# Windowed attention and feed-forward on eight cores: parts of steps 2, 6 and 7 in another order

## The chip, the cores and the metric

The kernel runs on all 8 cores of one Trainium2 chip. Each core has the engines TensorE (PE), VectorE (DVE), ScalarE (ACT), GpSimd (POOL) and SyncE (SP), which run their own instruction streams in order and wait for each other by semaphores. Each core takes 2 of 16 batches and does the same work on them; nothing is exchanged between cores. The time is that of the slowest core, in microseconds (us); three runs are taken and their median is quoted.

## What is computed

```python
# x, ctx: (16, 256, 256) f32; seen by the attention as 16 heads of 16
def attention(q, k, v, W, b):              # called with (layernorm(x), ctx, ctx)
    scores = einsum("bhqd,bhkd->bhqk", q, k) / 4
    scores = where(|q position - k position| > 64, -inf, scores)
    y = einsum("bhqk,bhkd->bhqd", softmax(scores), v)
    return y @ W.T + b
def ffn(x, wg, wu, wd):                    # integer weights / 127, hidden size 768
    return (silu(x @ wg.T) * (x @ wu.T)) @ wd.T
x = x + attention(layernorm(x), ctx, ctx, W, b)
out = x + ffn(layernorm(x), wg, wu, wd)
```

## The kernel before

A core's 512 rows are four tiles of 128 (two for each batch). The 16 heads of each of the two batches are taken in groups of four heads, so there are G = 8 groups, 0 to 3 of batch 0 and 4 to 7 of batch 1. PE's order is written out by hand in a loop over steps k = 0 to 7 (line 804) and a straight part behind it (line 829). The pieces of a step are small functions, and the code names the index of the group with each:

- turn_parts(g) transposes the split f16 parts of the normed x and of ctx for group g into PSUM (line 601); DVE or ACT copies them to `stack` (stacking, line 431).
- scores(g) computes the scores of group g with the queries on the partitions (lines 622 to 642), only to get maxima: max_inner(g) and max_outer(g) on DVE (lines 442 and 438) write the negative maxima to `neg`.
- neg_turn(g) transposes those maxima (lines 668 and 669); it waits for both maxima and, for g of 3 and more, for the copy of the heads of group g - 3 (line 665). neg_copy(g) on DVE (line 447) takes them to `negT`.
- scoresT(g, j) computes the scores again with the keys on the partitions, for the pair j of heads of the group (j = 0, 1), with the maxima added by a small matmul (line 693) ahead of the products (line 697). Head n's bank is one of three, so it waits until the exponential of head n - 3 is done (line 692).
- exps on ACT (line 331) takes the exponential of each head's bank; ACT's order in step g is heads_copy(g - 2), then the four exponentials of group g. mask on POOL (line 274) sets what lies outside the window to zero. In the last group masksT(n) instead adds a mask in PSUM ahead of the scores (line 677).
- sum_heads(g) multiplies the probabilities with the values and a column of ones (line 717), which gives the weighted sums and the divisors; it has waits of its own on lines 705 to 712. heads_copy on ACT (line 335) takes them to `heads`.
- heads_turn(i) transposes the sums of tile i back (line 732) into a PSUM bank, divide(i) on DVE (lines 454 and 456) divides them into `y`, y_turn(i) transposes y (line 738), yT_copy (line 499 for batch 0) copies it, and project(i) multiplies with the projection (line 752). Tiles 0 and 1 (batch 0) share one PSUM bank for heads_turn and y_turn: heads_turn(1) waits for divide(0), and y_turn for both divisions.

Before the change PE's order in a step is: scores(k), sum_heads(k - 3), scoresT(k - 1, 0), turn_parts(k + 2), neg_turn(k), scoresT(k - 1, 1). In step 1 both halves of scoresT stand ahead of neg_turn. In step 6 heads_turn(0) stands ahead of neg_turn(6) and heads_turn(1) at the step's end; in step 7 both y_turns stand right behind scores(7). On DVE divide(0) stands ahead of neg_copy(6), and divide(1) behind it.

Behind the loop come sum_heads(5), the last group with masksT, the projection of batch 0 and the sums of groups 6 and 7. Then batch 1's heads, the second layernorm, and the feed-forward (gate and up on line 778, down on line 791) follow.

Of the kernel before, what the change touches and what calls it, by code (L numbers as in the profile page):

```python
# [34 lines left out]
G = B * NG  # L35
LAST = GROUP * (G - 1)
# [20 lines left out]
def build_program():  # L57
# [22 lines left out]
    with es:  # L80
# [79 lines left out]
        def group(g):  # L160
            return g // NG, g % NG * (GROUP // 2)

        def rows(c):
            return slice(c * ROWS, (c + 1) * ROWS)
# [9 lines left out]
        def q_of(g, c, j):  # L174
            return stack[rows(c), g, 0, j]

        def k_of(g, c, j):
            return stack[rows(c), g, 1, j]

        def bank_turn(g):  # L180
            return psum[:, (TURN, STS[2], STS[1])[g] if g < 3 else TURN, :].bitcast(F16)

        def bank_st(n):
            return psum[:, STS[n % 3], :]


        def bank_heads(i):
            return psum[:, (TURN, TURN, SUMS, STS[2])[i], :]
# [19 lines left out]
        with nc.Block() as block:  # L208
# [184 lines left out]
            def _(dve):  # L393
# [35 lines left out]
                def stacking(g):  # L429
                    dve.wait_ge(s_tn, g + 1)  # L430
                    nc.vector.tensor_copy(stack[:, g].rearrange("p s j t -> p (s j t)"), bank_turn(g)).then_inc(s_stack, 1)  # L431
# [4 lines left out]
                def max_outer(g):  # L436
                    dve.wait_ge(s_SA, g + 1)
                    nc.vector.tensor_reduce(max_into(g, 0), bank_outer.rearrange("p (c j k) -> p c j k", c=2, j=2), AX_X, ALU.max, negate=True).then_inc(s_mA, 1)  # L438

                def max_inner(g):  # L440
                    dve.wait_ge(s_SB, g + 1)
                    nc.vector.tensor_reduce(max_into(g, 1), psum[:, INNER:INNER + 2, 0:2 * BAND].rearrange("p c (j k) -> p c j k", j=2),  # L442
                                            AX_X, ALU.max, negate=True).then_inc(s_mB, 1)

                def neg_copy(g):
                    dve.wait_ge(s_nT, g + 1)
                    nc.vector.tensor_scalar(negT[0:ROWS + 2, g % 2], psum[0:ROWS + 2, SUMS, T:2 * T], 1.0 / SHIFT, None, ALU.mult).then_inc(s_nc, 1)

                def sums(i):
                    return bank_heads(i).rearrange("p (h w) -> p h w", w=VW)  # L450

                def divide(i):
                    dve.wait_ge(s_hT, i + 1)
                    nc.vector.reciprocal(inv[:, i].unsqueeze(2), sums(i)[:, :, DH:DH + 1]).then_inc(s_inv, 1)
                    dve.wait_ge(s_inv, i + 1)
                    nc.vector.tensor_tensor(y[:, i], sums(i)[:, :, 0:DH], inv[:, i].unsqueeze(2).to_broadcast([P, HEADS, DH]),
                                            ALU.mult).then_inc(s_y, 1)
# [39 lines left out]
                def yT_copy():  # L497
                    dve.wait_ge(s_yT, QT)
                    nc.vector.tensor_copy(yT[:, 0:QT].rearrange("p i u q -> p (i u q)"), psum[:, TURN, :]).then_inc(s_yc0, 1)
# [35 lines left out]
                for g in range(1, G):  # L535
                    max_inner(g)
                    max_outer(g)
                    if g + 2 < G:
                        stacking(g + 2)
                    if g == G - 2:  # L540
                        divide(0)
                    neg_copy(g)
                    if g == G - 2:
                        divide(1)
                yT_copy()
                residual1(0)
                residual1(1)
# [25 lines left out]
            def _(pe):  # L573
# [85 lines left out]
                def neg_turn(g):  # L659
                    pe.wait_ge(s_mB, g + 1)  # L660
                    pe.wait_ge(s_mA, g + 1)
                    if g == 0:
                        pe.wait_ge(s_zero_n, 1)
                    if g >= 3:
                        pe.wait_ge(s_ho, g - 2)
                    dst = psum[0:ROWS + 2, SUMS, T:2 * T]
                    ends = dst.rearrange("p (c k) -> p c k", k=BLK)[:, 0:4:3, :]
                    nc.tensor.transpose(ends, neg[:, g % 2, 0, 0:ROWS + 2], ident[:])  # L668
                    nc.tensor.transpose(dst[:, BLK:3 * BLK], neg[:, g % 2, 1, 0:ROWS + 2], ident[:]).then_inc(s_nT, 1)


                def masksT(n):
                    pe.wait_ge(s_P, n - 2)
                    band = masks.rearrange("p m k -> p (m k)")
                    for q in range(QT):
                        lo = (QT - 1 - q) * WINDOW
                        mm(bank_st(n)[:, q * BAND:(q + 1) * BAND], ident_b[:], band[:, lo:lo + BAND], start=q == 0, stop=False, skip_group_check=True)

                def scoresT(g, j):
                    b, p0 = group(g)  # L680
                    n = GROUP * g + 2 * j
                    masked = g == G - 1
                    if g == 0 and j == 0:
                        pe.wait_ge(s_pick, 2)
                        pe.wait_ge(s_zero_n, 2)
                        pe.wait_ge(s_stackA, 2)
                    if j == 0:
                        pe.wait_ge(s_nc, g + 1)
                    for q in range(QT):
                        for c in range(2):  # L690
                            if q == 0 and n + c >= 3 and not masked:
                                pe.wait_ge(s_P, n + c - 2)
                            mm(bank_st(n + c)[:, q * BAND:(q + 1) * BAND], pick[rows(c), j], negT[rows(c), g % 2, q * WINDOW:q * WINDOW + BAND],  # L693
                               start=q == 0 and not masked, stop=False, skip_group_check=True)
                    for q in range(QT):
                        for c in range(2):
                            last = mm(bank_st(n + c)[:, q * BAND:(q + 1) * BAND], k_of(g, c, j)[:, q * P:(q + 1) * P],  # L697
                                      q_of(g, c, j)[:, q * WINDOW:q * WINDOW + BAND], start=False, stop=True, skip_group_check=True)
                            if q == QT - 1:
                                last.then_inc(s_ST, 1)  # L700
# [21 lines left out]
                def heads_turn(i):  # L722
                    b, q = divmod(i, QT)
                    pe.wait_ge(s_ho, NG * (b + 1))
                    if i == 0:
                        pe.wait_ge(s_stack, G - 2)
                    elif i == 1:
                        pe.wait_ge(s_y, 1)
                    else:
                        pe.wait_ge(s_P, B * HEADS)  # L730
                    for gi in range(NG):
                        last = nc.tensor.transpose(bank_heads(i)[:, gi * P:(gi + 1) * P], heads[:, b * NG + gi, q * P:(q + 1) * P], ident[:])  # L732
                    last.then_inc(s_hT, 1)

                def y_turn(i):
                    pe.wait_ge(s_y, max(i + 1, QT))
                    for u in range(DT):
                        last = nc.tensor.transpose(bank_y(i)[:, u * P:(u + 1) * P],  # L738
                                                   y[:, i].rearrange("p h d -> p (h d)")[:, u * P:(u + 1) * P], ident[:])
                    last.then_inc(s_yT, 1)  # L740
# [63 lines left out]
                for k in range(G):  # L804
                    scores(k)
                    if k == 0:
                        turn_parts(2)
                        turn_parts(3)
                        warm_up(FILL_STEP)
                        neg_turn(0)  # L810
                        continue
                    if k == G - 1:
                        y_turn(0)
                        y_turn(1)
                    if k >= 3:
                        sum_heads(k - 3)
                    scoresT(k - 1, 0)
                    if 1 < k and k + 2 < G:
                        turn_parts(k + 2)
                    if k == 1:  # L820
                        scoresT(0, 1)
                    if k == G - 2:
                        heads_turn(0)
                    neg_turn(k)
                    if k > 1:
                        scoresT(k - 1, 1)
                    if k == G - 2:
                        heads_turn(1)
                sum_heads(G - 3)
                masksT(LAST)  # L830
                masksT(LAST + 1)
                scoresT(G - 1, 0)
                masksT(LAST + 2)
# [61 lines left out]
```

## Time and profile before

| | us |
|---|---|
| median of 3 runs | 74.58 |
| lowest and highest run | 74.34 and 75.43 |
| the profiled execution, its own time | 75.14 |
| its span, first to last instruction of the slowest core (core 4) | 73.6 |
| spans of the 8 cores | 72.1 to 73.6 |

In that span PE is busy 60.9 us (83%), DVE 45.8, ACT 38.2 and POOL 33.3. The rows below come from the list of cores, the chain of work that ended last, and the timeline. A timeline's row is: start and duration in us, engine, line of the kernel, operation, written tile <- read tiles, form (partitions x elements), xcount of merged instructions, and in brackets the engine's idle time ahead of it with what ended it. The ends of matmuls are modelled, and groups overlap a little at their borders.

### The profile page before, as it was taken

Reading aid. Unit: us, or ns where it says so; the run is one execution under the profiler, and the core shown is the slowest. Engines: PE = TensorE matmul, PEld = TensorE weight load, DVE = VectorE, ACT = ScalarE, POOL = GpSimd, SP = SyncE. Lnnn points to the kernel's source line nnn. Section 1 sums busy time; section 2 is a strip of 40 time slices with the busy share of each in tenths; the row PEclk is TensorE's granted clock in tenths of the full one; section 3 lists DMA queues with packets and bytes.
Section 4 is the critical chain, followed back from the end, with each engine's and each line's share of the span. In section 5 each row is a group of like instructions: output and inputs, shape, how many; then the busy total and the mean of one; then the engine's idle time right before and its main releaser. Section 6 shows DMA issues by size and latency. Waiting matters only on the chain.

```text
span 73.6 us, 2663 instructions; the slowest of 8 cores (72.1 to 73.6 us)
## 1 busy us (share of the span) xinstructions
PE 60.9 (83%) x944; PEld 44.5 (60%) x944; DVE 45.8 (62%) x109; ACT 38.2 (52%) x89; POOL 33.3 (45%) x68
## 2 busy tenths in 40 slices
PE   0899079959779999998798899678998999999830
PEld 0898067636455757465464566365886878889500
DVE  0717989988964767575593405667483962668760
ACT  3503999564446564645505654577127284465600
POOL 4800054596989597969293840120007273300000
PEclk9999999999999999999999999999999999999999
DMA  0395000046043524444342500000000000002203
GB/s 0 75 340 156 0 0 9 0 93 124 9 58 58 77 35 50 70 39 77 31 76 25 91 0 0 0 0 0 9 0 0 0 0 0 4 9 71 76 20 122
DMA packets 2317, 3.32 MB, mean 45 GB/s; under 512 B 256, under 2 KB 1664, under 8 KB 2304
## 3 DMA queue, kind: packets, MB, share of 16 engines
q0 software_dynamic: 864, 1.18, 11.6%
q1 hardware_dynamic: 1440, 1.97, 9.4%
q8 instruction: 8, 0.13, 0.7%
q14 instruction: 5, 0.04, 0.3%
HBM read 3.80 MB, written 0.52 MB: 59 GB/s over the span
## 4 chain that ended last, share of the span: by engine, by line
PE 63%; DVE 10%; issue 9%; DMA 6%; ACT 5%; POOL 1%; DVEq 1%; ACTq 0%; POOLq 0%
PE psum L778 14%; PE psum L717 7%; PE psum L791 6%; DMA X<-x 6%; PE psum L752 5%; PE psum L601 5%; PE psum L693 4%; PE psum L641 3%; PE psum L635 3%; PE psum L622 3%; PE psum L697 3%; PE psum L668 2%; PE psum L732 2%; PE psum L738 1%; ACT probs L331 1%
## 5 line engine op out<-in xcount | busy, mean ns | idle before, releaser
L331 ACT ACTIVATE probs<-psum 128x384 f32<-128x384 f32 x32 | 14.0, 488 | 6.9 <-PE psum L697 6.8
L274 POOL TENSOR_SCALAR_AFFINE_SELECT probs<-probs 128x256 f32<-128x256 f32 (+2 forms) x32 | 14.2, 477 | 5.7 <-ACT probs L331 5.7
L442 DVE TENSOR_REDUCE neg<-psum 128x4 f32<-128x768 f32 x8 | 7.7, 956 | 2.6 <-PE psum L642 2.3
L297 POOL TENSOR_TENSOR hl<-hf,hh 128x256 f16<-128x256 f32 x6 | 4.0, 669 | 10.4 <-DVE var L471 7.4
L351 ACT ACTIVATE gs<-psum 128x256 f32<-128x256 f32 (+1 forms) x13 | 4.8, 366 | 7.2 <-PE psum L778 6.9
L489 DVE SCALAR_TENSOR_TENSOR hf<-psum,gs 128x256 f32<-128x256 f32 (+1 forms) x13 | 5.1, 402 | 4.2 <-ACT gs L351 4.1
L335 ACT ACTIVATE heads<-psum 128x256 f32<-128x256 f32 x8 | 3.1, 383 | 8.5 <-PE psum L717 8.5
L798 PE MATMUL psum<-ident 128*128 128x128 f32 x32 | 5.6, 345 | 2.2 <-POOL ident L231 2.2
L717 PE MATMUL psum<-probs,vals 128*32 128x192 f32 x128 | 6.7, 330 | 0.8 <-issue 0.4
L693 PE MATMUL psum<-negT,pick 64*128 64x192 f16 x64 | 6.0, 247 | 0.8 <-ACT probs L331 0.6
L798 PEld LDWEIGHTS psum<-ident 128*128 128x128 f32 x32 | 5.2, 255 | 2.2 <-issue 2.1
L791 PE MATMUL psum<-wdT,hh 128*128 128x256 f16 x24 | 5.9, 272 | 0.7 <-issue 0.3
L356 ACT ACTIVATE hh<-hf 128x256 f16<-128x256 f32 (+1 forms) x13 | 5.1, 394 | 1.9 <-DVE hf L489 1.9
L778 PE MATMUL psum<-xl,wgT 128*128 128x256 f16 (+1 forms) x26 | 6.1, 264 | 0.0
L778 PE MATMUL psum<-xh,wgT 128*128 128x256 f16 (+1 forms) x26 | 6.1, 264 | 0.0
L778 PE MATMUL psum<-xl,wuT 128*128 128x256 f16 (+1 forms) x26 | 6.1, 265 | 0.0
L778 PE MATMUL psum<-xh,wuT 128*128 128x256 f16 (+1 forms) x26 | 6.1, 264 | 0.0
L791 PE MATMUL psum<-wdT,hl 128*128 128x256 f16 x24 | 5.9, 272 | 0.0
L431 DVE COPY stack<-psum 128x1024 f16<-128x1024 f16 x6 | 4.1, 688 | 2.7 <-PE psum L601 2.7
L697 PE MATMUL psum<-stack 64*128 64x192 f16 x64 | 5.5, 242 | 0.0
L438 DVE TENSOR_REDUCE neg<-psum 128x4 f32<-128x512 f32 x8 | 5.4, 680 | 0.0
L407 DVE TENSOR_SCALAR xn<-X,mv,rstd 128x256 f32<-128x256 f32 x8 | 3.8, 501 | 2.4 <-POOL rstd L283 2.2
(96 smaller groups left out, 150.1 us busy)
## 6 DMA issues: line engine op xcount, KB each, us to landing
X<-x SPq DMA_DIRECT2D x2, 256.0 KB, 4.6
ctxs<-ctx SPq DMA_DIRECT2D x2, 256.0 KB, 4.8
out<-yo SPq DMA_DIRECT2D x4, 128.0 KB, 1.9
wgT<-wg POOLq DMA_DIRECT2D x2, 192.0 KB, 3.4
wuT<-wu POOLq DMA_DIRECT2D x2, 192.0 KB, 3.4
wdT<-wd POOLq DMA_DIRECT2D x2, 192.0 KB, 3.5
wpT<-wp SPq DMA_DIRECT2D x1, 256.0 KB, 3.4
bias_all<-bias SPq DMA_DIRECT2D x1, 128.0 KB, 4.1
```

The source lines that it names most:

```text
L274: nc.gpsimd.affine_select(out=p, in_=p, compare_op=ALU.is_ge, fill=0.0, base=base, pattern=[[0, size], [step, n]], channel_multiplier=cm). ...
L331: nc.scalar.activation(probs[:, n], bank_st(n)[:, 0:2 * BAND], ACT.Exp, scale=DH ** -0.5).then_inc(s_P, 1)
L356: nc.scalar.activation(hh[:, b, j, lo:hi], hf[:, n % GU_BUF, lo:hi], ACT.Copy).then_inc(s_hh, 1)
L438: nc.vector.tensor_reduce(max_into(g, 0), bank_outer.rearrange("p (c j k) -> p c j k", c=2, j=2), AX_X, ALU.max, negate=True).then_inc(s_m ...
L442: nc.vector.tensor_reduce(max_into(g, 1), psum[:, INNER:INNER + 2, 0:2 * BAND].rearrange("p c (j k) -> p c j k", j=2), AX_X, ALU.max, nega ...
L489: nc.vector.scalar_tensor_tensor(out=hf[:, n % GU_BUF, lo:hi], in0=bank_gu(n)[:, T + lo:T + hi], scalar=WSCALE * HSCALE, in1=gs[:, n % GU_ ...
L693: mm(bank_st(n + c)[:, q * BAND:(q + 1) * BAND], pick[rows(c), j], negT[rows(c), g % 2, q * WINDOW:q * WINDOW + BAND], start=q == 0 and no ...
L697: last = mm(bank_st(n + c)[:, q * BAND:(q + 1) * BAND], k_of(g, c, j)[:, q * P:(q + 1) * P], q_of(g, c, j)[:, q * WINDOW:q * WINDOW + BAND ...
L717: last = mm(psum[VW * r:VW * (r + 1), bank_sums(g), q * WINDOW:q * WINDOW + BAND], vals[:, b * QT + q, h0 + r, :], probs[:, GROUP * g + r, ...
L778: last = mm(bank_gu(n)[:, half * T + lo:half * T + hi], w[:, u, j * P:(j + 1) * P], part[:, b, u, lo:hi], start=u == 0 and v == 0, stop=u ...
L791: last = mm(bank_down(b * QT + q), part[:, b, j, q * P:(q + 1) * P], wdT[:, j, :], start=j == 0 and v == 0 and (b == 1 or q == 0), stop=j ...
L798: mm(psum[:, SUMS, 0:P], ident[:], ident[:], start=True, stop=True)
```

## The change

PE's order and DVE's order are rewritten in three places; no instruction is added or taken away.

- In step 2 scoresT(1, 1) stands ahead of neg_turn(2), as in step 1.
- heads_turn(0) goes from ahead of neg_turn(6) to the end of step 6, heads_turn(1) from the end of step 6 to behind scores(7), and the two y_turns of batch 0 from behind scores(7) to behind step 7. On DVE divide(0) goes behind neg_copy(6), and divide(1) into the last step, between max_outer(7) and neg_copy(7).
- masksT(28), the first mask of the last group (LAST = 28), goes ahead of sum_heads(5).

```diff
@@ DVE's order @@
                     max_outer(g)
                     if g + 2 < G:
                         stacking(g + 2)
+                    if g == G - 1:
+                        divide(1)
+                    neg_copy(g)
                     if g == G - 2:
                         divide(0)
-                    neg_copy(g)
-                    if g == G - 2:
-                        divide(1)
                 yT_copy()
@@ PE's order @@
                     if k == G - 1:
-                        y_turn(0)
-                        y_turn(1)
+                        heads_turn(1)
                     if k >= 3:
                         sum_heads(k - 3)
                     scoresT(k - 1, 0)
                     if 1 < k and k + 2 < G:
                         turn_parts(k + 2)
-                    if k == 1:
-                        scoresT(0, 1)
+                    if k in (1, 2):
+                        scoresT(k - 1, 1)
+                    neg_turn(k)
+                    if k > 2:
+                        scoresT(k - 1, 1)
                     if k == G - 2:
                         heads_turn(0)
-                    neg_turn(k)
-                    if k > 1:
-                        scoresT(k - 1, 1)
-                    if k == G - 2:
-                        heads_turn(1)
+                y_turn(0)
+                y_turn(1)
+                masksT(LAST)
                 sum_heads(G - 3)
-                masksT(LAST)
                 masksT(LAST + 1)
                 scoresT(G - 1, 0)
```

## Rows read from the trace of the kernel before

**Rows 1.** The list of cores: span and granted clock of the slowest.
```profile
core 4: 73.6 us, clock 0.999
```

**Rows 2.** The page, part 4: the chain that ended last, shares by engine.
```profile
PE 63%; DVE 10%; issue 9%; DMA 6%; ACT 5%; POOL 1%; DVEq 1%; ACTq 0%; POOLq 0%
```

**Rows 3.** Timeline of PE in step 2 (columns as told above).
```profile
18.76 0.40 PE L601 MATMUL psum<-ident_h,qparts 128*32 128x128 f16 x16
19.57 0.27 PE L668 MATMUL psum<-ident,neg 128*66 128x128 f32 x1 [0.41 <-DVE neg L438]
...
19.89 0.34 PE L693 MATMUL psum<-negT,pick 64*128 64x192 f16 x4
...
20.32 0.30 PE L622 MATMUL psum<-masks,ident_b 64*64 64x256 bf16 x4
```

**Rows 4.** Timeline of ACT and DVE in step 2.
```profile
18.63 0.87 ACT L331 ACTIVATE probs<-psum 128x384 f32<-128x384 f32 x2 [0.97 <-PE psum L697]
18.74 0.68 DVE L438 TENSOR_REDUCE neg<-psum 128x4 f32<-128x512 f32 x1
```

**Rows 5.** The page, part 5: the exponentials; busy us, mean ns, then idle before.
```profile
L331 ACT ACTIVATE probs<-psum 128x384 f32<-128x384 f32 x32 | 14.0, 488 | 6.9 <-PE psum L697 6.8
```

**Rows 6.** Timeline of PE in steps 6 and 7 and behind them.
```profile
34.48 0.63 PE L732 MATMUL psum<-ident,heads 128*128 128x128 f32 x4 [0.31 <-ACT heads L335]
34.94 0.27 PE L668 MATMUL psum<-ident,neg 128*66 128x128 f32 x1
...
36.15 0.63 PE L732 MATMUL psum<-ident,heads 128*128 128x128 f32 x4 [0.38 <-DVE y L456]
36.70 0.30 PE L622 MATMUL psum<-masks,ident_b 64*64 64x256 bf16 x4
...
37.81 0.63 PE L738 MATMUL psum<-ident,y 128*128 128x128 f32 x4
38.38 0.86 PE L717 MATMUL psum<-probs,vals 128*32 128x192 f32 x16
...
39.88 0.27 PE L668 MATMUL psum<-ident,neg 128*66 128x128 f32 x1 [0.21 <-ACT heads L335]
...
40.20 0.53 PE L693 MATMUL psum<-negT,pick 64*128 64x192 f16 x4
...
41.16 0.86 PE L717 MATMUL psum<-probs,vals 128*32 128x192 f32 x16 [0.27 <-POOL probs L274]
...
42.38 0.34 PE L693 MATMUL psum<-negT,pick 64*128 64x192 f16 x4
```

**Rows 7.** Timeline of DVE in steps 6 and 7.
```profile
33.53 0.68 DVE L438 TENSOR_REDUCE neg<-psum 128x4 f32<-128x512 f32 x1
...
35.57 0.42 DVE L456 TENSOR_TENSOR y<-psum,inv 128x256 f32<-128x256 f32 x1
...
38.45 0.68 DVE L438 TENSOR_REDUCE neg<-psum 128x4 f32<-128x512 f32 x1
40.38 0.42 DVE L447 TENSOR_SCALAR negT<-psum 66x256 f16<-66x256 f32 x1 [1.25 <-PE psum L669]
40.72 0.68 DVE L499 COPY yT<-psum 128x512 f32<-128x512 f32 x1
```

**Rows 8.** Timeline of ACT in steps 6 and 7.
```profile
33.85 0.38 ACT L335 ACTIVATE heads<-psum 128x256 f32<-128x256 f32 x1 [0.96 <-PE psum L717]
34.26 0.87 ACT L331 ACTIVATE probs<-psum 128x384 f32<-128x384 f32 x2
...
39.77 0.87 ACT L331 ACTIVATE probs<-psum 128x384 f32<-128x384 f32 x2
```

**Rows 9.** The first sum_heads on PE, and one of its waits (sequencer, line 708).
```profile
21.71 0.86 PE L717 MATMUL psum<-probs,vals 128*32 128x192 f32 x16 [0.41 <-issue]
...
L708 PEldq EVENT_SEMAPHORE  x2: 51/51/51, 21.5 to 38.1; - x2
```

## The prediction

> **What bounds the kernel now.** I read four views, from coarse to fine. The list of cores names the slowest one: core 4, at a granted clock of 0.999, so TensorE (PE) runs at its upper level, 2.4 GHz [rows 1]. The other rows are of this core, whose span is the kernel's. The chain that ended last puts 63% of the span on PE, and only 10% and 5% on VectorE (DVE) and ScalarE (ACT) [rows 2]: what shortens PE's time shortens the kernel. Then PE's timeline: where does PE sit idle inside the two stretches that the change reorders?
>
> In step 2 the transposes of group 4's parts end at 18.76 + 0.40 = 19.16 us; the next PE work, the transposes of the maxima (neg_turn(2)), starts only at 19.57, 0.41 idle [rows 3]. It waits for max_outer(2) on DVE, which ends at 18.74 + 0.68 = 19.42 [rows 4]: release to start is 0.15. Queued behind neg_turn(2) stands scoresT(1,1), which doesn't need the maxima of group 2.
>
> In steps 6 and 7 PE idles before heads_turn(0) (0.31, for the copy of the heads on ACT), before heads_turn(1) (0.38, for the division on DVE), before neg_turn(7) (0.21) and before sum_heads(5) (0.27), and the second matmul group of scoresT(6,1) at 40.20 is held by an exponential [rows 6]. That is 1.17 us of marked idle, all of it in chains PE to DVE or ACT and back.
>
> **Step 2, part by part.** scoresT(1,1) moves ahead of neg_turn(2). Nothing is added: 8 matmuls, which take 20.32 - 19.89 = 0.43 of PE's order [rows 3], go into the hole of 0.41. Their own waits: the second bank needs the exponential of head 4, which starts on ACT at 18.63 and takes 0.49 [rows 4, 5], so it ends at 19.12. How long after such an exponential the group ends can be read at scoresT(6,1): its exponential ends at 39.77 + 0.49 = 40.26 [rows 8], and the group ends at 41.16 - 0.27 = 40.89 [rows 6], 0.63 later. So scoresT(1,1) ends by the model at 19.12 + 0.63 = 19.75; groups here start some 0.07 ahead of the modelled end of the one before (36.15 + 0.63 against 36.70; 37.81 + 0.63 against 38.38), so neg_turn(2) starts between 19.57 (its maxima) and 19.68. I take 19.60. From the start of neg_turn to that of what follows it is 40.20 - 39.88 = 0.32 [rows 6]; with the further waits ahead of scores(3) I take 0.35. scores(3) starts at 19.95 in place of 20.32: **0.37 us** less, between 0.29 (19.68 + 0.35) and 0.43 (19.57 + 0.32). What is late next: neg_copy(2) on DVE, by 0.03, at most 0.11; its readers come a whole scores(3) later. The copies and exponentials of ACT for that pair come earlier, which costs nothing. From there PE has work without a break until step 6, except the 0.41 ahead of the first sum_heads (21.71), marked "issue" [rows 9].
>
> **Steps 6 and 7.** Removed from the order: nothing; heads_turn(0), heads_turn(1), both y_turns, masksT(28) and both divisions move back. I go through the new order in the old clock, without the 0.37.
> - neg_turn(6) now follows scoresT(5,0) directly. It needs max_outer(6) (33.53 + 0.68 = 34.21 [rows 7]) and heads_copy(3) (33.85 + 0.38 = 34.23 [rows 8]); with 0.15 to 0.25 from release to start I take 34.46, in place of 34.94.
> - scoresT(5,1) 0.32 later, at 34.78; its exponential (head 20) ends at 34.26 + 0.49 = 34.75 [rows 5, 8], just in time. It takes 0.43 and a little: heads_turn(0) starts at 35.25.
> - scores(7) follows heads_turn by 36.70 - 36.15 = 0.55 [rows 6]: 35.80 in place of 36.70.
> - divide(0): its y ends 35.57 + 0.42 - 34.48 = 1.51 after heads_turn(0) starts [rows 6, 7], at 36.76. On DVE max_inner(7) is queued behind it; before, max_outer(7) ended 38.45 + 0.68 - 36.70 = 2.43 after scores(7) began [rows 6, 7], so now at about 38.25 to 38.3; neg_turn(7) wants it only at 38.99 (below): cover 0.6.
> - heads_turn(1) now stands behind scores(7) and waits for y(0), as its transposes overwrite the bank that divide(0) reads: 36.76 + 0.16 (35.99 to 36.15 before) = 36.92. scores(7) is through at about 36.80, so 0.1 of idle stays of the 0.38. This is the tight place: each 0.1 that y(0) is later costs 0.1. Queued behind it on PE are sum_heads(4) and all that follows.
> - sum_heads(4) comes 0.57 after the four transposes (38.38 - 37.81 [rows 6]): 37.49 in place of 38.38, 0.89 earlier.
> - From the start of sum_heads(4), neg_turn(7) comes 1.50 and head 24's exponential 1.39 later [rows 6, 8]: 38.99 and 38.88, the latter ending at 39.37, and scoresT(6,1) 0.63 later, at 40.00. divide(1) is done on DVE by about 39.0, ahead of neg_copy(7), which cannot start before 38.99 + 0.50 = 39.49 (40.38 - 39.88 [rows 6, 7]): covered, with 0.5 to spare.
> - The two y_turns now follow scoresT(6,1): 39.93, for 0.57. Here 0.57 of work goes back onto the path ahead of the last group, and sum_heads(5)'s idle of 0.27 goes: its maxima are down by 39.9 and its other waits run under the transposes. masksT(28) and sum_heads(5) only swap, so from the end of the y_turns to scoresT(7,0) it is 42.38 - 41.16 = 1.22 as before [rows 6]: 39.93 + 0.57 + 1.22 = 41.72 in place of 42.38: **0.66 us** less.
> - yT_copy on DVE, which project(0) needs, starts about when the y_turns' transposes end (40.6) and takes 0.68 [rows 7]: 41.35, before scoresT(7,0) even starts. No DMA is moved past: POOL's mask(5) and the second load of wdT behind it come earlier by as much as their exponentials.
>
> Behind scoresT(7,0) the order is as before, and every engine is fed by PE, so all of it shifts.
>
> Sum: 0.37 + 0.66 = 1.03 us. The profiled execution took 75.14 us (span 73.6): 74.11. The median of the runs shown is 74.58, 0.56 under the profiled one: 73.55, so **73.6 us**, 1.4% less.
>
> **A rule that speaks against it.** sum_heads(4) has four waits of its own; where such waits stand bare, as ahead of sum_heads(0), PE shows 0.41 of idle, while the same wait at 38.1 costs nothing, as it runs under y_turn's transposes [rows 6, 9]. The Trainium skill, Perfetto Trace Analysis, section "Sequencer-only Instruction (DRAIN, etc)", says that a wait which is an instruction of its own holds the sequencer until it is met, and only then is the next one fetched; with heads_turn(1) stuck on y(0), the four behind it can't be worked off early. By that rule at its harshest the sum would be the 0.41 poorer; by the row it stays, as four transposes stand ahead of sum_heads(4) again. The trace has both cases, so it is a rival below.
>
> **Rivals.**
> 1. Forecast: both holes are filled, about 73.6 (73.3 to 73.9 by the bounds of the two terms). Chance 0.58.
> 2. scoresT(5,1) isn't faster for standing further ahead: heads_turn(0) comes only after the end that scoresT(5,1) has now, 36.15 - 0.38 = 35.77 [rows 6], less the 0.07: 35.70 for 35.25, and 0.45 of the 0.66 goes. 74.0. For it: its exponential is 0.03 from being the limit, and exponentials of ACT are queued behind heads_copy(3). Against: head 20's is done at 34.75. 0.10.
> 3. The waits ahead of sum_heads(4) show, 0.41: 74.0. For it: the idle at 21.71; against: the place at 38.38. 0.07.
> 4. The idle of 0.41 ahead of the first sum_heads isn't tied to PE's order. If its end is fixed in time, the 0.37 is lost: 73.9 (0.06). If the earlier start swallows it, 0.41 more: 73.1 (0.05). "Issue" names nobody who ended it, so both stay open [rows 9].
> 5. The gain is hidden later: something behind scoresT(7,0) doesn't follow PE. 74.5. The chain's shares speak against it. 0.07.
> 6. Slower: divide(0) stands ahead of max_inner(7) on DVE, and heads_turn(1), which waits for it, ahead of sum_heads(4) on PE. From y(0) at 36.65 on, every bit of delay goes onto the path one to one; at 36.76 + 0.66 the second term is gone, at 36.76 + 1.03 = 37.8 the kernel is as before, and beyond, slower (75.0 with y(0) at 38.2). For it: the loop PE, DVE, PE had 0.38 of idle before. Against: heads_turn(0)'s input is there from 34.23, a microsecond before it is needed. 0.07, of which 0.03 beyond 2%.
>
> **Numbers.** Predicted 73.6. From 73.0 to 74.5 lie cases 1 to 4 but for the tails, and part of 5; the runs before scatter by 0.24 below and 0.85 above their median, which is why the ends stand a little outside 73.1 and 74.3. A difference of 2% is about what a measurement of this kernel can tell from no change; it is 1.5 us here, 73.1 on the fast side. Faster by over 2%: 0.07 (the better half of 4, and a lucky median). Slower by over 2%: 0.04. Within: 0.89.
>
> **What would show it.** Step 2: the 0.41 ahead of neg_turn(2) gone, and scores(3) starting 0.8 after the end of turn_parts(4), not 1.16. Step 6: heads_turn(0) without an idle of its own, right ahead of scores(7), and a rest of some 0.1 before heads_turn(1). Step 7: sum_heads(5) without idle, y_turn directly behind scoresT(6,1). From the second half of turn_parts(4) to scoresT(7,0) it is 42.38 - 18.76 = 23.62 now [rows 3, 6], and 22.6 should be left. Wrong I would be if a new idle stood before sum_heads(4), if y(0) ended more than 1.6 after heads_turn(0) began, or if the stretch behind scoresT(7,0) grew; a granted clock below 0.99 would make the comparison void.

## The result, and the profile after

| | before | after |
|---|---|---|
| median of 20 runs each, us | 75.06 | 74.17 |
| lowest and highest, us | 74.34 and 76.22 | 73.53 and 75.76 |
| profiled execution, us | 75.14 | 74.14 |
| its span, slowest core, us | 73.6 (core 4) | 72.6 (core 6) |

The ratio after to before is 0.9912, with a 95% interval from 0.9886 to 0.9939. It is formed from undisturbed executions alone, so it isn't the ratio of the two medians. Of 75.06 it makes 0.66 us (0.46 to 0.86): a small gain, within 2%, and less than the 1.03 of the forecast's sum.

The slowest core in the list of cores, and the page's part 4, of the kernel after:

```profile
core 6: 72.6 us, clock 1.000
...
PE 69%; issue 8%; DVE 7%; DMA 5%; ACT 5%; POOL 1%; DVEq 0%; ACTq 0%; POOLq 0%
```

PE's share of the chain rises from 63 to 69%, and DVE's falls from 10 to 7% [rows 2], as it should if PE waits less for DVE.

Timeline of PE in step 2, kernel after, core 6 (columns as in the section on before):

```profile
18.33 0.40 PE L601 MATMUL psum<-ident_h,qparts 128*32 128x128 f16 x16
18.66 0.50 PE L693 MATMUL psum<-negT,pick 64*128 64x192 f16 x4
18.93 0.39 PE L697 MATMUL psum<-stack 64*128 64x192 f16 x4
19.25 0.30 PE L668 MATMUL psum<-ident,neg 128*66 128x128 f32 x1
19.59 0.30 PE L622 MATMUL psum<-masks,ident_b 64*64 64x256 bf16 x4
...
20.98 0.86 PE L717 MATMUL psum<-probs,vals 128*32 128x192 f32 x16 [0.41 <-issue]
```

scoresT(1,1) at 18.66 fills the hole ahead of neg_turn(2), and scores(3) starts at 19.59, 0.86 after the end of turn_parts(4) (18.33 + 0.40); it was 1.16 [rows 3]. So 0.30 went at this place, 0.07 less than the 0.37 forecast: neg_turn(2) starts 19.25 - 18.73 = 0.52 after turn_parts(4), where the forecast had taken 0.44 (0.52 was its latest).

The same in steps 6 and 7:

```profile
33.21 0.34 PE L693 MATMUL psum<-negT,pick 64*128 64x192 f16 x4
...
34.06 0.27 PE L668 MATMUL psum<-ident,neg 128*66 128x128 f32 x1 [0.34 <-ACT heads L335]
...
34.86 0.66 PE L732 MATMUL psum<-ident,heads 128*128 128x128 f32 x4
35.45 0.30 PE L622 MATMUL psum<-masks,ident_b 64*64 64x256 bf16 x4
...
36.55 0.63 PE L732 MATMUL psum<-ident,heads 128*128 128x128 f32 x4
37.11 0.86 PE L717 MATMUL psum<-probs,vals 128*32 128x192 f32 x16
...
38.62 0.27 PE L668 MATMUL psum<-ident,neg 128*66 128x128 f32 x1 [0.22 <-ACT heads L335]
...
39.55 0.66 PE L738 MATMUL psum<-ident,y 128*128 128x128 f32 x4
...
40.30 0.86 PE L717 MATMUL psum<-probs,vals 128*32 128x192 f32 x16
...
41.36 0.34 PE L693 MATMUL psum<-negT,pick 64*128 64x192 f16 x4
```

The idles ahead of both heads_turns (0.31 and 0.38) and of sum_heads(5) (0.27) [rows 6] are gone; neg_turn(6) has one of 0.34 in their place, and neg_turn(7) keeps its own. From the second half of turn_parts(4) to scoresT(7,0) it is now 41.36 - 18.33 = 23.03, where 22.6 was forecast and 23.62 stood before. The copy of the heads on ACT that neg_turn(6) waits for, and on DVE y(0) and the copy of y:

```profile
33.39 0.38 ACT L335 ACTIVATE heads<-psum 128x256 f32<-128x256 f32 x1 [0.96 <-PE psum L717]
```

```profile
35.98 0.42 DVE L456 TENSOR_TENSOR y<-psum,inv 128x256 f32<-128x256 f32 x1
...
40.31 0.69 DVE L499 COPY yT<-psum 128x512 f32<-128x512 f32 x1 [0.78 <-PE psum L738]
```

**Where the time went, stretch by stretch.** The table sets the slowest cores side by side; each number is the distance between the first matmuls (line 622) of two scores, or of the first project (line 752), in the timelines.

| stretch, us | before, core 4 | after, core 6 |
|---|---|---|
| start of the span to scores(0) | 10.85 | 10.41 |
| scores(2) to scores(3) | 3.29 | 2.99 |
| scores(3) to scores(4) | 3.98 | 3.98 |
| scores(5) to scores(6) | 3.88 | 4.15 |
| scores(6) to scores(7) | 4.85 | 4.05 |
| scores(7) to project(0) | 6.29 | 6.53 |
| scores(0) to the end | 62.76 | 62.20 |

The two profiled executions lie 1.00 us apart, as the sum said. But 0.44 of that is the load at the start, which the change doesn't touch: scores(0) starts anywhere between 9.27 and 10.85 on the cores of these two executions. The order itself gave 0.56 on these two cores, and as a mean over all eight 0.70 (62.77 to 62.07). As means, it is made up of 0.58 in steps 6 and 7 (11.17 to 10.58 from scores(6) to project(0); 11.14 to 10.58 on the two cores of the table) and of only 0.10 in steps 2 to 5 (14.84 to 14.74 from scores(2) to scores(6)), though scores(2) to scores(3) is some 0.3 shorter on all eight cores; the 0.02 that is left lies behind the gate and up matmuls, where the cores scatter by more. So 0.2 of the first term is given back somewhere between step 3 and step 5. That is what the experiments are about.

**Where it is given back.** The first sum_heads on PE, kernel after, cores 0, 1, 3 and 6:

```profile
21.12 0.86 PE L717 MATMUL psum<-probs,vals 128*32 128x192 f32 x16 [0.96 <-POOL probs L274]
20.54 0.86 PE L717 MATMUL psum<-probs,vals 128*32 128x192 f32 x16 [0.68 <-POOL probs L274]
20.61 0.86 PE L717 MATMUL psum<-probs,vals 128*32 128x192 f32 x16 [0.41 <-issue]
20.98 0.86 PE L717 MATMUL psum<-probs,vals 128*32 128x192 f32 x16 [0.41 <-issue]
```

Before, this idle was 0.41 on seven cores and 0.68 on one [rows 9]. After, it is 0.96 on two, 0.68 on two and 0.41 on four. POOL is named as releaser on two of them, but its masks of group 0 are long done (on core 0 at 18.93); what comes late are PE's waits themselves. PE's sequencer stands still ahead of the first of them (line 705), and then takes them one by one: on core 0 PE is at the place at 20.16, and the four waits of lines 705 to 712 are recorded between 20.69 and 21.01, some 0.1 apart.

### The profile page after: what moved, and what is told of

Same layout as the page of the kernel before. It is cut to its first block, busy times and chain, and to the rows that moved or that the text cites. A ratio compares the mean times of both kernels' runs of the same rounds, so it can differ in the third digit from the quotient of the medians.

```text
span 72.6 us, 2663 instructions; the slowest of 8 cores (71.5 to 72.6 us)
## 1 busy us (share of the span) xinstructions
PE 62.4 (86%) x944; PEld 45.8 (63%) x944; DVE 46.0 (63%) x109; ACT 38.2 (53%) x89; POOL 33.3 (46%) x68
## 3 DMA queue, kind: packets, MB, share of 16 engines
q0 software_dynamic: 864, 1.18, 11.9%
## 4 chain that ended last, share of the span: by engine, by line
PE 69%; issue 8%; DVE 7%; DMA 5%; ACT 5%; POOL 1%; DVEq 0%; ACTq 0%; POOLq 0%
PE psum L778 15%; PE psum L717 7%; PE psum L693 6%; PE psum L791 6%; PE psum L601 6%; DMA X<-x 5%; PE psum L752 5%; PE psum L697 3%; PE psum L635 3%; PE psum L668 3%; PE psum L641 3%; PE psum L622 3%; PE psum L732 2%; PE psum L738 1%; ACT kparts L308 1%
## 5 line engine op out<-in xcount | busy, mean ns | idle before, releaser
L798 PE MATMUL psum<-ident 128*128 128x128 f32 x32 | 6.8, 403 | 2.2 <-POOL ident L231 2.2
L798 PEld LDWEIGHTS psum<-ident 128*128 128x128 f32 x32 | 6.5, 311 | 2.2 <-issue 2.1
```

Of the source, the lines that this page charges most:

```text
L798: mm(psum[:, SUMS, 0:P], ident[:], ident[:], start=True, stop=True)
```

## The experiments

What the idle goes with shows in the trace's DMA records: around 16 to 20 us a fetch of 16 KB of instructions (queue q8) runs, shortly behind SP's load of the projection's weights (256 KB, `wpT`) and beside the end of its load of the bias (128 KB), both issued at about 14 us. The share of q8 in a window, times 16 engines and its length, is how long the fetch took: in the kernel after, from 15.5 to 20.5 us, on core 0 and on core 4,

```profile
q8 instruction: 1, 0.02, 3.0%
...
q8 instruction: 1, 0.02, 1.9%
```

which is 0.030 x 16 x 5.0 = 2.4 us and 1.5 us. (That q8 serves PE is concluded from what follows; no row names the engine.) The long fetch doesn't simply share the DMA engines with the weights. These had landed before the fetch began on all eight cores: on core 0 at 13.62 + 3.0 = 16.6, with the fetch from 17.02 to 19.45. From 17 to 18.8 us that core's DMA engines had almost nothing else to move:

```profile
q8 instruction: 1, 0.02, 8.4%
q1 hardware_dynamic: 16, 0.01, 1.8%
```

So the runs below show whether the load makes the fetch late, and leave open by what way it does. Theory: the later this fetch ends before PE gets to the first sum_heads, the longer PE stands there, so that a PE that is earlier only waits longer. Rivals: the idle is a matter of the waits alone, and what is given back comes from step 2's order or from POOL; or step 2 isn't worth anything at all.

**1. Step 2 alone.** Before, with only this part:

```diff
-                    if k == 1:
-                        scoresT(0, 1)
+                    if k in (1, 2):
+                        scoresT(k - 1, 1)
...
-                    if k > 1:
+                    if k > 2:
                         scoresT(k - 1, 1)
```

> Only scoresT(1,1) ahead of neg_turn(2); everything else as before. Scores(2) to scores(3) should fall from 3.27 to 2.99 us on every core (-0.28 to -0.30). Theory A (the idle ahead of the first sum_heads ends at a time set by PE's supply of instructions, not by PE's order): part of it comes back there, the idle growing from 0.41 to 0.69 or 0.96 on about half of the cores, so the kernel gains only 0.1 us or so, a ratio of 0.998 (0.996 to 1.000). Theory B (that idle moves with PE's order, and the cores that showed more of it did so by chance): the whole 0.30 us stays, ratio 0.996, and one core in eight shows more than 0.41, as before. Steps 6 and 7 as before: 4.85 us from scores(6) to scores(7).

Measured: 74.90 against 75.21, ratio 0.9995 (0.9947 to 1.0043). scores(2) to scores(3) is 2.99 to 3.01 on all cores, 0.29 shorter, and the first sum_heads idles 1.51, 0.68 and 0.96 on three cores in place of 0.41. The place gains, the kernel doesn't.

**2. The other two parts alone.** The kernel after, with the lines of step 2 as before.

> Step 2 as before; heads, divisions, turns of y and the first mask as in the changed kernel. Theory A: scores(6) to scores(7) 4.05 us in place of 4.85, scores(7) to project(0) 6.53 in place of 6.29, so 0.56 us less, ratio 0.9925; the idle ahead of the first sum_heads stays 0.41 on seven cores of eight, as step 2 is not earlier. Theory B: the same stretches, as it differs only in step 2. A third reading, that the two parts need each other: less than 0.3 us less, ratio above 0.996.

Measured: 74.29, ratio 0.9849 (0.9741 to 0.9957). scores(6) to scores(7) is 4.05 and scores(7) to project(0) 6.53, as in the kernel after; seven of eight cores idle 0.41 ahead of the first sum_heads. As means over the cores, scores(0) to the end is 62.12 us, against 62.77 before and 62.07 after: 0.65 of the 0.70 stands in this part.

**3. The projection's weights later.** The kernel after; on SP:

```diff
                 sp.wait_ge(s_nc, 1)
-                sp.dma_start(wpT[:], wp_in).then_inc(ld_wp, 16)
                 sp.dma_start(bias[:], bias_in.partition_broadcast(P)).then_inc(ld_bias, 16)
+                sp.wait_ge(s_nc, 4)
+                sp.dma_start(wpT[:], wp_in).then_inc(ld_wp, 16)
```

> The changed kernel, but SP issues the load of the projection weights (256 KB) only after neg_copy(3) rather than after neg_copy(0); the bias load stays. Theory A, with the loads of 14 to 19 us as what delays PE's instructions: the fetch that now takes 1.0 to 2.4 us there takes about 1.0 to 1.3, the idle ahead of the first sum_heads is 0.41 on all eight cores, and the kernel is 0.1 to 0.3 us faster than the changed one: ratio to the kernel before 0.988. Theory B: the idle is as in the changed kernel, 0.41 to 0.96 by chance, ratio 0.991. If the later load disturbs another fetch, an idle of 0.2 to 0.5 appears between 24 and 31 us, and the ratio is 0.991 or worse.

Measured: 74.40, ratio 0.9943 (0.9896 to 0.9990): no faster than the kernel after. The forecast of 0.988 missed. Yet the mechanism is there: the fetch takes 0.90 to 1.26 us instead of 0.98 to 2.43, and the idle is 0.41 on all eight cores. The slowest core, core 0, lost it again at turn_parts(7), where scores(5) to scores(6) takes 4.70:

```profile
29.70 0.39 PE L602 MATMUL psum<-ident_h,qparts 128*32 128x128 f16 x15
30.83 0.22 PE L602 MATMUL psum<-ident_h,qparts 128*32 128x128 f16 x1 [0.74 <-issue]
```

The last of 16 transposes waits for nobody ("issue"). I come back to it behind run 12.

**4. The mask.** The kernel after, with masksT(28) behind sum_heads(5) again:

```diff
                 y_turn(1)
-                masksT(LAST)
                 sum_heads(G - 3)
+                masksT(LAST)
                 masksT(LAST + 1)
```

> The changed kernel with masksT(28) put back behind sum_heads(5). Both theories: y_turn's transposes already cover the waits of sum_heads(5), so from y_turn to scoresT(7,0) it stays 1.81 us, ratio 0.991 as the changed kernel. If the mask is what covers those waits, 0.1 to 0.2 us of idle appears ahead of sum_heads(5) and the ratio is 0.993.

Measured: 74.14, ratio 0.9869 (0.9798 to 0.9940). scores(7) to project(0) is 6.53 with either order: this part of the change is worth nothing, as the sum had it ("only swap").

**5. More load at the fetch.** The kernel after, with a second copy of the weights into a spare buffer, whose landing the first project waits for as well:

```diff
                 sp.dma_start(bias[:], bias_in.partition_broadcast(P)).then_inc(ld_bias, 16)
+                sp.dma_start(spare[:], wp_in).then_inc(ld_wp, 16)
...
-                        pe.wait_ge(ld_wp, 16)
+                        pe.wait_ge(ld_wp, 32)
```

> The changed kernel with a second copy of the projection weights (256 KB, into a buffer that nobody reads) loaded by SP right behind the bias, so that the loads of 14 to 19 us last some 1.5 to 2 us longer. Theory A (PE's instructions arrive late because they share the DMA engines with these loads): the instruction fetch of 17 to 19 us ends later still, and the idle ahead of the first sum_heads is 0.69 us or more on at least six of the eight cores, where the changed kernel has it on four; the time is 0.1 to 0.4 us above the changed kernel's. Theory B (by chance): four cores in eight or fewer, and no difference in time.

Measured: 74.91 us in the profiled execution, and 76.72 to 78.07 in the other five, with a median of 75.58 for the kernel before; there is no ratio with an interval, and nothing is argued from these times. In the trace six of eight cores idle more than 0.41 ahead of the first sum_heads, core 2 longest:

```profile
21.84 0.86 PE L719 MATMUL psum<-probs,vals 128*32 128x192 f32 x16 [2.05 <-POOL probs L276]
```

Here the fetch ended at 20.13, 0.34 after PE had come to the place at 19.79. More load ahead of the fetch, a later fetch, a longer idle: the theory, with its cause doubled.

**6. The weights later still.** As run 3, with `sp.wait_ge(s_nc, 7)`.

> The changed kernel, with the load of the projection weights behind neg_copy(6) (about 35 us; project(0) needs them at about 42). Theory A: the idle ahead of the first sum_heads is 0.41 us on all cores, as with the load behind neg_copy(3), and the idle in turn_parts(7) is back to that of the changed kernel (scores(5) to scores(6) 3.7 to 3.9, one or two cores 4.15, none at 4.7); 0.1 to 0.3 us faster than the changed kernel, ratio 0.988. Theory B: as the changed kernel, ratio 0.991. If the weights come too late, project(0) shows an idle for a DMA.

Measured: 74.37, ratio 0.9875 (0.9803 to 0.9947). The idle is 0.41 on six cores and 0.15 on two.

**7. And the up-weights spread.** Run 6, with POOL's loads of the gate, up and down halves in this order by group:

```diff
-                    if g < 6:
-                        weights(g // 2, g % 2)
+                    for i, half in (((0, 0),), ((0, 1),), (), ((1, 0),), ((1, 1), (2, 0)), ((2, 1),), ())[g]:
+                        weights(i, half)
```

> As the run before, and POOL issues the two loads of the up weights one group later (behind mask(3) and mask(4) in place of mask(2) and mask(3)). Theory A, carried to the next fetch: without a load beside it the fetch of 27 to 28.5 us takes 0.9 to 1.0, and scores(5) to scores(6) is 3.7 to 3.9 us on all cores, no 4.15; ratio 0.986 to 0.988. If turn_parts(7)'s idle isn't a late fetch, it stays as it was, 4.15 on one or two cores.

Measured: 73.95, ratio 0.9845 (0.9795 to 0.9895), not told apart from the kernel after, measured beside it (run 8). The expectation missed on the second idle: scores(5) to scores(6) is 4.15 on four of eight cores, where none was expected. The load of the up-weights isn't what holds turn_parts(7): on core 1, which has this idle, the fetch there took 1.26 us (26.77 to 28.03) with no load beside it.

**8. The kernel after again**, beside runs 5 to 7.

> The changed kernel once more, beside the three others on the same chip. Theory A: scores(2) to scores(3) 2.99 us on all cores, more than 0.41 us of idle ahead of the first sum_heads on about half of the cores; ratio 0.991. Theory B: one core in eight with more than 0.41, ratio 0.988 to 0.989.

Measured: 74.12, ratio 0.9833 (0.9769 to 0.9897), against 0.9912 in the main comparison: two sets of the same kernel lie 0.8% apart. Four cores are at 0.41, the others between 0.96 and 1.51.

**9. Can sum_heads(4) come before heads_turn(1)?** An attempt to take what is left in step 7:

```diff
-                    if k == G - 1:
-                        heads_turn(1)
                     if k >= 3:
                         sum_heads(k - 3)
                     scoresT(k - 1, 0)
+                    if k == G - 1:
+                        heads_turn(1)
...
-                y_turn(0)
-                y_turn(1)
                 masksT(LAST)
                 sum_heads(G - 3)
+                y_turn(0)
+                y_turn(1)
```

and on DVE divide(1) stands behind neg_copy(7).

> The changed kernel with step 7 ordered once more: heads_turn(1) goes behind scoresT(6,0), so sum_heads(4) follows scores(7) without the wait for y(0); on DVE neg_copy(7) stands ahead of divide(1); the y_turns go behind sum_heads(5). If the wait for y(0) ahead of sum_heads(4) is the tight place of steps 6 and 7, as the prediction's steps have it: scores(7) to sum_heads(4) falls from 1.66 to about 1.05 us, and scores(7) to scoresT(7,0) from 5.91 to about 5.4; 0.4 to 0.5 us less than the changed kernel, ratio to the kernel before about 0.980 to 0.984. If heads_copy(4) and the exponentials of group 6 on ACT set the pace instead: the idle only moves to neg_turn(7) or to the y_turns, 0.1 us or less, ratio as the changed kernel's, 0.983 to 0.991.

Measured: 75.17 against 75.11, ratio 0.9964 (0.9915 to 1.0013): it loses most of what the change gained. From scores(6) to project(0) core 0 takes 11.02, against 10.58 after the change and 11.14 before. PE, core 0:

```profile
34.54 0.30 PE L620 MATMUL psum<-masks,ident_b 64*64 64x256 bf16 x4
...
35.67 0.86 PE L715 MATMUL psum<-probs,vals 128*32 128x192 f32 x16
...
38.81 0.86 PE L715 MATMUL psum<-probs,vals 128*32 128x192 f32 x16 [0.34 <-POOL probs L274]
39.60 0.66 PE L736 MATMUL psum<-ident,y 128*128 128x128 f32 x4
...
40.35 0.34 PE L691 MATMUL psum<-negT,pick 64*128 64x192 f16 x4
...
41.52 1.10 PE L750 MATMUL psum<-wpT,yT 128*128 128x256 f32 x4 [0.39 <-issue]
```

and on DVE

```profile
40.36 0.69 DVE L499 COPY yT<-psum 128x512 f32<-128x512 f32 x1 [1.37 <-PE psum L736]
```

sum_heads(4) comes 1.13 after scores(7) instead of 1.66, but scoresT(7,0) 5.81 instead of 5.91: the y_turns, which stood ahead of sum_heads(5) and covered its waits, now stand behind it, and it has an idle of 0.34 again. Then project(0) is late as well. The copy of y ends at 41.05 and project(0) starts 0.47 later; three more waits are queued between the wait for the copy and the matmul. The Trainium skill, Perfetto Trace Analysis, section "Sequencer-only Instruction (DRAIN, etc)", has such a wait hold the sequencer until it is met, the next one being fetched only then; the trace agrees, at 0.47 here against the 0.15 at neg_turn(2) [rows 3, 4].

**10. The same with run 7's loads.**

> The same order of step 7, with the projection weights loaded in step 6 and the up weights one group later. Theory A (the instruction fetch is delayed by loads): 0.41 us of idle ahead of the first sum_heads on all cores, and the gain of the run before kept: ratio about 0.980. Theory B: as the run before.

Measured: 74.38, ratio 0.9936 (0.9897 to 0.9975). The first sum_heads idles 0.41 on all cores, and scores(7) to project(0) is 6.98 on seven of them for 6.53: run 9's loss, on top of run 7's state.

**11. Step 2 without the load.** Run 1 with run 6's SP lines.

> The kernel before with the step-2 part alone, and the projection weights loaded only behind neg_copy(6). Theory A: with the load out of the way of the fetch the step-2 part keeps its 0.30 us: scores(2) to scores(3) 2.99, scores(3) to scores(4) 3.98 on all cores, ratio 0.996 or less. If the late instructions are not why the step-2 part alone brought nothing that could be measured, the ratio is again 0.998 to 1.002.

Measured: 74.60, ratio 0.9942 (0.9889 to 0.9994). Idle of 0.41 on seven cores and 0.15 on one. By itself it looks as if step 2's part paid once the load is gone. It needs the control:

**12. The load alone.** The kernel before with run 6's SP lines, and nothing else.

> The kernel before with nothing changed but the load of the projection weights, which goes behind neg_copy(6): the control of the run of the step-2 part without that load. Theory A (the late instructions cost only where PE gets to the first sum_heads early): the kernel before shows 0.41 us of idle there on seven of eight cores anyway, so it stays the same, ratio 0.998 to 1.001, scores(2) to scores(3) 3.29 and scores(3) to scores(4) 3.98 on all cores. If moving the load is what made the step-2 run faster, the ratio is 0.994 to 0.996 here too.

Measured: 74.71, ratio 0.9953 (0.9912 to 0.9994). The theory of the fetch, as I had drawn it then, expected 0.998 to 1.001 here, and missed: the idle fell, to 0.15 on six cores. Core 0 of run 12, with no idle that the view would mark, and core 0 of run 11:

```profile
20.54 0.86 PE L718 MATMUL psum<-probs,vals 128*32 128x192 f32 x16
```

```profile
20.32 0.86 PE L718 MATMUL psum<-probs,vals 128*32 128x192 f32 x16 [0.41 <-issue]
```

So even the 0.41 of the kernel before was mostly a late fetch, and the gain of run 11 was the load's. Between the two stands step 2's part alone, with the load gone: a ratio of 0.9942 against 0.9953, and 14.71 against 14.64 us from scores(2) to scores(6) as a mean over the cores. It gains 0.30 at its place and nothing by step 6.

These two runs also show where the gain goes. On all their cores the fetch starts 3.95 to 4.07 us after scores(1), which is ahead of the place that step 2's part changes, so the part doesn't move it. PE, though, comes to the first sum_heads 7.24 us after scores(1) in run 11 and 7.53 in run 12. By that it comes 2.05 us after the end of the fetch in place of 2.43, as means, and seven cores idle 0.41 where six idled 0.15. As means, 0.13 is given back from scores(3) to scores(4), and 0.27 from scores(5) to scores(6), where the next such place lies (turn_parts(7), below).

**All runs together.** For each of the 112 cores of the 14 profiled executions (before, after and the runs) I read from the trace when the fetch that runs between 16 and 20.2 us ended and when PE came to the first sum_heads, that is the start of its row less the idle:

| PE comes so long after the fetch's end, us | idle there, us |
|---|---|
| 2.33 and more | 0.15 |
| 1.21 to 2.32 | 0.41 |
| 0.94 to 1.20 | 0.68 |
| 0.71 to 0.90 | 0.96 |
| 0.49 | 1.23 |
| 0.26 to 0.35 | 1.51 |
| -0.34 (fetch not ended) | 2.05 |

One core is out of line (0.74 with 1.23: core 7 of run 8, which the last section shows).

The load moves the fetch in both its start and its length. With the weights moved back (runs 3, 6, 7, 10, 11, 12; 48 cores) the fetch starts 3.95 to 4.78 us after scores(1), by 4.29 on all but three, and takes 0.90 to 1.43. With them at their place (56 cores) it starts 3.95 to 5.98 after it, later than 4.29 on 23 cores, and takes 0.92 to 2.50. With the second copy as well (run 5) it starts 4.92 to 6.66 after it.

The idle at turn_parts(7) is the same thing at the next fetch but one: from the end of the q8 fetch at 26 to 29 us to the last transposes, 1.79 us and more goes with no idle, 1.13 to 1.72 with 0.13 or a little less, 0.91 to 1.18 with 0.41, 0.73 and 0.91 with 0.68, and 0.58 with 0.96, again with one core out of line. It is the first table moved by one step. In run 3, core 0, the lag was 0.58 and the idle 0.96; on core 6 of the kernel after, 1.02 and 0.41:

```profile
29.73 0.39 PE L601 MATMUL psum<-ident_h,qparts 128*32 128x128 f16 x15
30.31 0.22 PE L601 MATMUL psum<-ident_h,qparts 128*32 128x128 f16 x1 [0.19 <-issue]
```

(The view's 0.19 counts from the modelled end of the 15th.) This was read afterwards from the runs, and none was made to test it by itself.

## Why the forecast was right and wrong

**Start.** The forecast of 73.6 was set against the median of three runs, 74.58; over 20 runs the kernel before has 75.06, 0.48 more. The sum against the profiled execution gave 74.11, close to the 74.17 and the 74.14 measured, but by luck: 0.44 us of the difference of the two profiled executions lies ahead of scores(0). What compares is the gain, 1.03 forecast and 0.66 (0.46 to 0.86) measured. It lacks 0.37, and the stretches say where: 0.07 was never gained at step 2's place, 0.20 of what was gained there was given back, and the second term was 0.08 to 0.10 smaller.

**The step that failed** is the end of the part on step 2: "From there PE has work without a break until step 6, except the 0.41 ahead of the first sum_heads". I carried the 0.37 whole across that place, and left what would happen there to rival 4, at 0.06. At the place itself 0.30 was gained, on all cores, near the lower bound of 0.29. But by scores(6) 0.10 of it was left (14.84 to 14.74), and nothing where the load was out of the way (runs 11 and 12). It was rival 4's first half: the idle's end is not tied to PE's order but to an instruction fetch, which step 2's part doesn't bring forward. PE came to two such places 0.30 sooner after the fetch, and idled longer there. The trace before already had the sign of it, a core with 0.68 for 0.41; I read only the slowest core.

**The second term** had its mechanism right and was 0.10 too large: 0.56 for 0.66. Of that 0.06 lies at neg_turn(6): the copy of the heads ends at 33.39 + 0.38 = 33.77, and neg_turn(6) starts at 34.06, 0.29 behind it, where the forecast had 34.46 - 34.23 = 0.23; it starts 0.85 after scoresT(5,0). The other 0.04 lies between heads_turn(0) and scores(7) (35.45 - 34.86 = 0.59 for 0.55). Behind scores(7) it went as worked out: scoresT(7,0) comes 41.36 - 35.45 = 5.91 later, forecast 5.92.

**The rivals.** 2, scoresT(5,1) held by its exponential: no, heads_turn(0) starts 34.86 - 34.06 = 0.80 after neg_turn(6), forecast 35.25 - 34.46 = 0.79. 3, the bare waits of sum_heads(4): no, it comes 37.11 - 36.55 = 0.56 after heads_turn(1), without idle; run 9 shows what such waits do where nothing stands ahead of them. 5, hidden behind scoresT(7,0): no, project(0) to the first gate and up matmuls is 8.94 before and after. 6, y(0) late: no, it ends 35.98 + 0.42 - 34.86 = 1.54 after heads_turn(0), 0.03 more than forecast and under the 1.6 named. Run 2 shows that this part alone makes nearly the whole gain.

**The mask** was costed at nothing, and run 4 agrees.

**Left open:** what makes the idle step by 0.27; by what way the load of the weights, which in the kernel after had landed before, makes the fetch start up to two microseconds later or take 2.4 us; and whether the fetch at turn_parts(7) can be had earlier. No run beat the kernel after by more than the runs scatter: run 7 came to 73.95 beside 74.12 for the kernel after (run 8).

## What to carry to other kernels

An idle marked "issue" at the same place on every core is a bound of its own: look at its length on all the cores and at the instruction fetch (q8) ahead of it before counting work moved in front of it as gain. A large load which isn't needed soon is better not issued shortly ahead of such a fetch: moving one SP line took 0.20 us off scores(2) to scores(6) of the kernel before (run 12; by the ratio 0.35, 0.05 to 0.66), where step 2's reordering, which had promised 0.37, left 0.10 or nothing. On the kernel after, no gain from moving it could be measured (runs 3 and 6). And a control that changes only the helping condition (run 12) is what keeps a gain from being booked to the wrong edit.

## What the runs showed of the hardware

PE's time at a place can depend on how long ago its instructions were fetched, in steps of about 0.27 us, from 0.15 with a fetch that ended 2.3 us before to 2.05 with one not yet ended; and the fetch of 16 KB takes 0.90 to 1.43 us where the 256 KB load has been moved away and 0.92 to 2.50 with it issued some 3 us ahead, although in the kernel after the load had landed ahead of each of these fetches. Waits that PE's sequencer takes one behind the other come some 0.1 us apart (on core 0 of the kernel after four between 20.69 and 21.01).

In one execution of run 8, on core 7, PE idled 1.23 us ahead of the first sum_heads, and the granted clock fell to the lower level (1.2 GHz) behind it. Busy times by stretch: window, length, busy us and count of PE, PEld, DVE, ACT and POOL, granted clock, DMA share, GB/s:

```profile
21.00:22.00 1.00, 0.51 (x12) 0.51 (x16) 0.64 (x2) 0.00 (x0) 1.00 (x3) 0.89 0.97 166
22.00:23.00 1.00, 1.00 (x16) 0.38 (x10) 0.00 (x0) 0.12 (x1) 0.98 (x3) 0.50 0.16 27
23.00:25.00 2.00, 2.00 (x42) 1.12 (x37) 0.38 (x1) 1.14 (x3) 0.63 (x1) 0.50 0.57 71
25.00:28.00 3.00, 2.96 (x75) 2.01 (x78) 2.19 (x4) 1.35 (x4) 1.31 (x3) 0.97 0.11 21
```

The sums of the first group took 1.28 us there in place of 0.86. Core 2 of run 5 idled 2.05 us and kept its clock, so the idle alone doesn't settle it, and what else it takes no run here shows.
